# Attention output projection moved from a stage after the loop over head pairs into that loop, with GpSimd scaling and adding the parts

## The diff under test

- Each pair's output is projected in the next pair's loop: the sums are copied to SBUF by ScalarE and transposed by TensorE, VectorE takes the reciprocal of 16 values per partition and multiplies it by the gate, TensorE projects the unscaled output, each head by itself, in two calls of eight matmuls, and ScalarE copies each call's two banks to SBUF. GpSimd then scales these parts and adds them to `x`, in eight operations at eight tiles. For the last pair VectorE does scaling and adding straight from PSUM.
- The trip of the outputs through DRAM and the stage `join_heads` are gone. The bias is added in the first pair, and the ternary weights are made in the last pair.
- In `prepare`, VectorE rounds the context ahead of the query, and GpSimd waits for the context's own transfers and no longer for the rounded copy.
- An entry moves from the third to the first tile of each chunk.

```diff
@@ -164,9 +164,11 @@
             pool.memset(g.one_row[DH:DH + 1, :].bitcast(F32), 1.0).then_inc(consts, 1)
             step = chain(pool, dc_step)
             pool.wait_ge(consts, 6)
-            pool.wait_ge(ctx_ready, 1)
+            pool.wait_ge(ctx_in[0], 16)
             for c in range(KCH):
                 at, width = c * BANK, chunk_width(c)
+                if at + width > half:
+                    pool.wait_ge(ctx_in[1], 16)
                 if c == 0:
                     step(pool.tensor_copy(diff[:, 0:P], g.ctxT[:, 0:P]))
                 first = max(at, P)
...
@@ -190,15 +192,15 @@
             dve.tensor_copy(wk_r[:, :], wk[:, :]).then_inc(wk_ready, 1)
             dve.wait_ge(turned, 1)
             dve.tensor_copy(xnT[:, :].rearrange("p (b n) -> p b n", b=2), banks[:, 0:2, :]).then_inc(xnT_ready, 1)
-            dve.wait_ge(q_ready, 1)
-            dve.tensor_copy(g.q_hi[:, :], q[:, :]).then_inc(q_hi_ready, 1)
-            dve.wait_ge(q_hi_ready, 1)
-            dve.tensor_tensor(g.q_lo[:, :], q[:, :], g.q_hi[:, :].bitcast(F32), ALU.subtract)
             dve.wait_ge(ctx_in[0], 16)
             dve.tensor_copy(g.ctx_r[:, 0:half], g.ctxT[:, 0:half])
             dve.wait_ge(ctx_in[1], 16)
             dve.tensor_copy(g.ctx_tail[:, :], g.ctxT[:, TILES * P:NK])
             dve.tensor_copy(g.ctx_r[:, half:NK], g.ctxT[:, half:NK]).then_inc(ctx_ready, 1)
+            dve.wait_ge(q_ready, 1)
+            dve.tensor_copy(g.q_hi[:, :], q[:, :]).then_inc(q_hi_ready, 1)
+            dve.wait_ge(q_hi_ready, 1)
+            dve.tensor_tensor(g.q_lo[:, :], q[:, :], g.q_hi[:, :].bitcast(F32), ALU.subtract)
             for e in range(QT * SPANS):
                 d, blk = divmod(e, QT)
                 dve.wait_ge(risen, e + 1)
...
@@ -1101,7 +1094,7 @@
         return (ENTRIES, None, None) if i == 0 else (None, None, None)
     if b > CHUNKS:
         return None, None, None
-    return ((None, 8 * b, None), (8 * b + 1, 8 * b + 2, None), (8 * b + 3, 8 * b + 4, 8 * b + 5),
+    return ((None, 8 * b, 8 * b + 1), (8 * b + 2, 8 * b + 3, None), (8 * b + 4, 8 * b + 5, None),
             (8 * b + 6, 8 * b + 7, None))[i]
...
@@ -1117,11 +1110,18 @@
         return "last", p + 1
     if i == 1 and b == 0 and p > 0:
         return "sums", p - 1
-    if i == 1 and b == 2 and p > 0:
-        return "spread", p - 1
+    if t == 3 and p > 0:
+        return "turn", p - 1
+    if t in (5, 15) and p > 0:
+        return "out", p - 1, t // 10
+    if i == 1 and b == 6 and not more:
+        return ("size",)
     if i == 1 and b == 5 and p + 2 < PAIRS:
         return "q", p + 2, 0
     return None
+
+
+ADD_TILES = {7: (0, 0), 8: (0, 1), 9: (0, 2), 11: (0, 3), 16: (1, 0), 17: (1, 1), 20: (1, 2), 24: (1, 3)}
 def pass_of(e, head):
...
@@ -1175,11 +1175,12 @@
             entry(p + 1, third)
             work = side_work(p, t)
             if work is not None:
-                event(work, **{"scalar" if work[0] == "last" else "vector": 1})
+                event(work, **{"scalar" if work[0] in ("last", "sums", "out") else "vector": 1})
                 if work[0] == "q":
                     event(("q", p + 2, 1), vector=1)
-    event(("sums", PAIRS - 1), vector=1)
-    event(("spread", PAIRS - 1), vector=1)
+    event(("sums", PAIRS - 1), scalar=1)
+    event(("turn", PAIRS - 1), vector=1)
+    event(("out", PAIRS - 1, 0), vector=1)
     return full, before, after
...
@@ -1224,15 +1225,24 @@
         v = sb("v", [P, VRING, 4, P])
         p_ring = sb("p_ring", [P, RING, NQ])
         den = sb("den", [P, 2, 2, NQ])
-        o_raw, inverse = sb("o_raw", [P, 2, BANK]), sb("inverse", [P, BANK])
+        o_raw, inverse = sb("o_raw", [P, 2, BANK]), sb("inverse", [P, 4, 4])
+        size, bound = sb("size", [P, 2]), sb("bound", [P, 2, 2])
         banks = core.psum("banks_d", [P, 8, BANK], ctx)
         s_banks, o_banks, aux = banks[:, 0:4, :], banks[:, 4:6, :], banks[:, 6:8, :]
         v_in = [core.sem(f"v_in{i}") for i in range(VRING)]
         block = ctx.enter_context(nc.Block())
+
+        def totals(p):
+
+            return den[:, p % 2, 0, 0:BANK]
+
+        def y_part(p):
+
+            return den[:, p % 2, 1, :].rearrange("p (b n) -> p b n", b=2)
         def group(p, n):
...
@@ -1255,22 +1265,35 @@
                         sp.dma_start(v[:, ci % VRING, 0:2, :], g.v_dram[4 * c:4 * c + 2, :, cols].rearrange("t k d -> k t d"))\
                             .then_inc(v_in[ci % VRING], 16)
                         sp.dma_start(v[0:TAIL, ci % VRING, 2, :], g.v_dram[TILES, 0:TAIL, cols]).then_inc(v_in[ci % VRING], 16)
-                    if p > 0 and c == 5:
-                        sp.wait_ge(aux_dve, after["spread", p - 1][1])
-                        sp.dma_start(g.o_dram[p - 1], o_raw[:, :, :].rearrange("p h n -> p (h n)")).then_inc(g.o_out, 16)
-            sp.wait_ge(aux_dve, after["spread", PAIRS - 1][1])
-            sp.dma_start(g.o_dram[PAIRS - 1], o_raw[:, :, :].rearrange("p h n -> p (h n)")).then_inc(g.o_out, 16)
         @block.gpsimd
         def _(pool):
+            def add_out(p, h, step):
+
+                pool.wait_ge(aux_act, after["out", p, h][0])
+                pool.wait_ge(inverted, p + 1)
+                pool.wait_ge(bias_added, 1)
+                if p or h or step:
+                    pool.wait_ge(x_added, 8 * p + 4 * h + step)
+                head = step // 2
+                y = y_part(p)[:, head, :].rearrange("p (i n) -> p i n", i=4)
+                if step % 2 == 0:
+                    pool.tensor_tensor(y, y, inverse[:, :, 2 * h + head:2 * h + head + 1].to_broadcast([P, 4, P]), ALU.mult)\
+                        .then_inc(x_added, 1)
+                else:
+                    x = g.x[:, 4 * h:4 * h + 4, :]
+                    pool.tensor_tensor(x, x, y, ALU.add).then_inc(x_added, 1)
+
             for p in range(PAIRS):
                 for n in range(GROUPS):
                     G, t, h, ci, keys = group(p, n)
+                    if p > 0 and h == 0 and t - 1 in ADD_TILES:
+                        add_out(p - 1, *ADD_TILES[t - 1])
                     acc, new = den[0:keys, p % 2, h, SPLIT:NQ], p_ring[0:keys, G % RING, SPLIT:NQ]
                     pool.wait_ge(p_ready, G + 1)
                     if t == 0:
                         if p >= 2:
-                            pool.wait_ge(aux_full, full["sums", p - 2])
+                            pool.wait_ge(x_added, 8 * (p - 2) + 8)
                         pool.tensor_copy(acc, new).then_inc(den_pool, 1)
                     else:
                         pool.wait_ge(den_pool, G - 1)
...
@@ -1384,13 +1407,41 @@
                                          den[:, p % 2, h, head * BANK:(head + 1) * BANK], start=True, stop=True)
                 last.then_inc(aux_full, 1)
-            def spread(p):
-                aux_free("spread", p)
-                pe.wait_ge(inverted, 4 * p + 4)
-                for h in range(HALVES):
-                    last = pe.matmul(aux[:, h, :], g.select[:, h, :], inverse[:, :], start=True, stop=True)
+            def turn_sums(p):
+
+                aux_free("turn", p)
+                for i in range(4):
+                    last = pe.transpose(aux[:, 0, i * P:(i + 1) * P], totals(p)[:, i * P:(i + 1) * P], g.ident[:, :])
                 last.then_inc(aux_full, 1)
+            def out_project(p, h):
+
+                aux_free("out", p, h)
+                pe.wait_ge(o_copied, 2 * p + 1 + h)
+                for i in range(4):
+                    for head in range(2):
+                        rows = slice(head * DH, (head + 1) * DH)
+                        last = pe.matmul(aux[:, head, i * P:(i + 1) * P], o_raw[rows, h, i * P:(i + 1) * P],
+                                         g.w_out[rows, p, :], start=True, stop=True)
+                last.then_inc(aux_full, 1)
+
+            def out_last():
+
+                pe.wait_ge(p_ready, GROUPS * PAIRS)
+                pe.wait_ge(o_copied, 2 * PAIRS)
+                for i in range(4):
+                    for head in range(2):
+                        rows = slice(head * DH, (head + 1) * DH)
+                        last = pe.matmul(s_banks[:, head, i * P:(i + 1) * P], o_raw[rows, 1, i * P:(i + 1) * P],
+                                         g.w_out[rows, PAIRS - 1, :], start=True, stop=True, skip_group_check=True)
+                last.then_inc(s_ready, 1)
+
+            def add_sizes():
+                aux_free("size")
+                pe.wait_ge(size_ready, 2)
+                pe.matmul(aux[:, 0, 0:2], g.ones[:, :], size[:, :], start=True, stop=True).then_inc(aux_full, 1)
+
+            pe.wait_ge(g.last_in, 16 * len(g.last_loads))
             project(0, 0)
             for h in range(HALVES):
                 scores(0, h)
...
@@ -1418,13 +1469,19 @@
                             project_last(p + 1)
                         if work[0] == "sums":
                             add_up(p - 1)
-                        if work[0] == "spread":
```

(190 more changed lines are left out.)

5 lines of the change are left out of this document (2 added, 3 removed).

## What the kernel has to compute

```python
# layer 1 attention: 16 heads of 64
xn = _layernorm(x, ln_gamma, ln_beta)
q = (xn @ w_q).reshape(B, SQ, NUM_HEADS, DIM_HEAD)
k, v = jnp.split(context @ w_kv, 2, axis=-1)          # then split into heads
scores = jnp.einsum('bqhd,bkhd->bhqk', q * SCALE, k)
attn = jax.nn.softmax(scores, axis=-1)
out = jnp.einsum('bhqk,bkhd->bqhd', attn, v).reshape(B, SQ, INNER)
out = out @ w_out + b_out
return out * jnp.tanh(gate[0])                          # added to x

# ternary weights of the layer 1 feed-forward
scale = jnp.maximum(jnp.mean(jnp.abs(w)), 1e-08)
w_t = jnp.clip(jnp.round(w / scale), -1.0, 1.0)
return w + jax.lax.stop_gradient(w_t - w)
```

## Baseline

| | before |
|---|---|
| time, median of 3 (lowest to highest) | 2394.97 us (2390.13 to 2395.66) |
| the profiled execution's own time | 2395.56 us |
| its span in the profile | 2393.5 us |
| mean granted TensorE clock | 0.981 |
| PE busy | 2296.4 us (96%) |
| DVE (VectorE) busy | 1771.7 us (74%) |
| ACT (ScalarE) busy | 1582.6 us (66%) |
| POOL (GpSimd) busy | 1024.8 us (43%) |

### One profiled run, no edit

The page is one execution under the profiler, slowest core; times in us unless marked ns, Lnnn a source line. Parts: engine busy times, 40 slices in busy tenths (PEclk is TensorE's granted clock), DMA queues, the critical chain, the costliest instruction groups (busy, mean ns, idle before and its releaser), DMA issues. The chain is left out here.

```text
span 2393.5 us, 37986 instructions
## 1 busy us (share of the span) xinstructions
PE 2296.4 (96%) x12683; PEld 1231.0 (51%) x12683; DVE 1771.7 (74%) x3226; ACT 1582.6 (66%) x2243; POOL 1024.8 (43%) x901
## 2 busy tenths in 40 slices
PE   6899798989999999999999999999999999999996
PEld 3788695544444444444444444444444444444445
DVE  6788415768887888788888887888788788876663
ACT  5676336867776777677767776776777677765551
POOL 5100120015454545444554454455445445457880
PEclk9999899989999999999999999999999999999997
DMA  2000215420000000000000000000000000000002
GB/s 71 1 1 1 65 36 191 181 102 18 14 12 19 23 14 17 14 27 14 12 19 23 14 17 14 23 19 12 14 28 14 16 23 14 17 14 28 18 8 88
DMA packets 81757, 75.07 MB, mean 31 GB/s; under 512 B 4856, under 2 KB 65048, under 8 KB 81184
## 3 DMA queue, kind: packets, MB, share of 16 engines
q1 hardware_dynamic: 81568, 72.67, 9.2%
HBM read 41.71 MB, written 30.95 MB: 30 GB/s over the span
## 5 line engine op out<-in xcount | busy, mean ns | idle before, releaser
L1277 POOL TENSOR_TENSOR den<-den,p_ring 128x416 f32<-128x416 f32 (+1 forms) x800 | 948.0, 1188 | 826.3 <-ACT p_ring L1438 826.3
L1438 ACT ACTIVATE p_ring<-banks_d 128x1024 f32<-128x1024 f32 (+1 forms) x816 | 827.7, 1023 | 145.4 <-PE banks_d L1298 114.4
L1546 DVE TENSOR_TENSOR den<-den,p_ring 128x608 f32<-128x608 f32 (+1 forms) x800 | 823.7, 1040 | 39.5 <-ACT p_ring L1438 35.1
L1312 PE MATMUL banks_d<-p_ring,v 128*64 128x512 f32 (+1 forms) x3264 | 827.1, 610 | 0.0
L1522 DVE CUSTOM_DVE_ANT_0 rise<-banks_d,rise 128x512 f32<-128x512 f32 x672 | 462.1, 688 | 244.5 <-PE banks_d L1335 240.9
L1448 ACT ACTIVATE rise<-banks_d 128x512 f32<-128x512 f32 x672 | 401.0, 597 | 232.1 <-PE banks_d L1335 231.5
L1298 PE MATMUL banks_d<-q,kk 64*128 64x512 f32 x3264 | 533.3, 402 | 0.0
L1298 PEld LDWEIGHTS banks_d<-q,kk 64*128 64x128 f32 x3264 | 300.1, 186 | 99.5 <-ACT p_ring L1438 29.2
L1312 PEld LDWEIGHTS banks_d<-p_ring,v 128*64 128x64 f32 (+1 forms) x3264 | 182.8, 135 | 320.5 <-issue 239.2
L1298 PE MATMUL banks_d<-q,kl 64*128 64x512 f32 x1632 | 327.3, 391 | 0.0
L1335 PE MATMUL banks_d<-ahead,q 64*128 64x512 f32 x1344 | 306.3, 445 | 6.4 <-DVE q L1535 3.0
(11 more groups left out here) (257 smaller groups left out, 2223.5 us busy)
## 6 DMA issues: line engine op xcount, KB each, us to landing
v_scratch<-v_stage SPq DMA_DIRECT2D x100, 256.0 KB, 2.0
v<-v_scratch SPq DMA_DIRECT2D x96, 256.0 KB
o_scratch<-o_raw SPq DMA_DIRECT2D x8, 512.0 KB, 4.0
o_all<-o_scratch SPq DMA_DIRECT2D x8, 512.0 KB, 7.4
up<-in_c_fc SPq DMA_DIRECT2D x8, 256.0 KB, 2.7
down<-in_c_proj SPq DMA_DIRECT2D x8, 256.0 KB, 3.1
ctxT<-in_ctxT SPq DMA_DIRECT2D x1, 1602.0 KB, 11.4
ctxT<-in_ctxT SPq DMA_DIRECT2D x1, 1600.0 KB, 7.9
```

The costliest lines, as they stand in the source:

```text
L1277: pool.tensor_tensor(acc, acc, new, ALU.add).then_inc(den_pool, 1)
L1312: last = pe.matmul(o_banks[rows, h, :], v[0:keys, ci % VRING, t % 4, rows], p_ring[0:keys, G % RING, head * BANK:(head + 1) * BANK], start ...
L1438: act.activation(p_ring[0:keys, G % RING, :].rearrange("p (b n) -> p b n", b=2), s_banks[0:keys, 2 * h:2 * h + 2, :], ACT.Exp, scale=scale ...
L1546: dve.tensor_tensor(acc, acc, new, ALU.add).then_inc(den_vector, 1)
```

## Measured

About level: a run takes 0.34% less time than it did.

The changed kernel takes 2385.52 us (median of 4, 2383.68 to 2387.62); the kernel before takes 2395.15 us (median of 4) beside it. The ratio is 0.9966, 95% interval 0.9953 to 0.9979: faster by 0.34%, some 8 to 10 us. The two profiled spans differ by 11.5 us (2393.5 and 2382.0).

A forecast was written before the change was run, and what follows sets the result against it. TensorE, without a gap in the loop, was taken to pay its added work in full; -6.7 (start) - 21.5 (end) + 9 + 3 + 5 (loop) = -11 us, so 2384 us, range 2373 to 2399.

The forecast's parts named there:

- The start: Before the loop: GpSimd starts once the context has landed, the first-maxima search with the query at about 22.8 us; gain 6.7 us.
- The end: From last sums to residual, 34.5 us: only sums, copy, transposes, reciprocal, projection and additions remain, estimated 13 us; gain 21.5 us.
- TensorE's and ScalarE's added work in the loop: Seven pairs: projections and transposes less the 1.98 us spread, 9 us; waits for two ScalarE copies, 3 us.
- GpSimd's work in the middle pairs: Loop before the last pair: no term in the sum; only the slower case charged it, 2.5 us in every pair.
- the way to a slower kernel: Loop: halves not overlapping, 3.7 us a pair, and GpSimd's 64 operations delaying exponentials, 2.5 us each; 2409 us; slower, chance 0.13.
- The moved entry: Loop, an entry moved between tiles of each chunk: the count of matmuls stays, so it costs nothing.
- The last pair: Last pair of the loop: GpSimd, at 148.0 of 179 us, takes eight more operations and VectorE the ternary weights; 5 us.

## Looking back

### Why the prediction was right in the total, and which steps were off

The main cause of the measured gain: the stage behind the loop over head pairs is nearly gone. From the last sums of the denominators to the feed-forward it took 34.9 us before and takes 8.9 us now, 26.0 us less, and the way to the loop became 7.1 us shorter, while the loop itself became 21.2 us longer. That is 11.5 us in the profiles and 8 to 10 in the times. The 26.0 us are read from the two traces; no run puts the old stage back. The forecast was 11 us, 2384 us for a measured 2385.5. Of the loop's growth its sum left out the largest part; that the total came out so close is luck. A tile below is one of the 51 steps of at most 128 keys that a pair of heads takes.

- **The start: right.** GpSimd was to begin with the context's transfer and the search for the first maxima with the query, 6.7 us earlier. In the profile the search began 5.5 us earlier and the loop 7.1 us; in five more profiles of kernels with the same start the loop began 5.8 to 6.8 us earlier. With only this part put back the loop began at 515.5 us, as before, and the ratio to the kernel before rose from 0.9966 to 0.9988.
- **The end: right in kind, 4.5 us too small.** What remains behind the last sums was put at 13 us and takes 8.6, of which VectorE's sixteen additions are 4.5 us and eight projection matmuls 1.16 us. The 13 us were not divided, so which part was too high stays open. The clock is one difference to the old stage: the new matmuls there ran at the full granted clock, while the four records of the old spread of the reciprocals had run at 0.50, 3.75 us where the loop had 1.98.
- **TensorE's and ScalarE's added work in the loop: too large.** Forecast was 12 us over seven pairs, 9 for matmuls and 3 for waits at the shared banks. The four tiles with this work (3, 5, 9 and 15) together grew by 1.2 us in each of six pairs and 1.3 in the last, 8.3 us in all. A projection record takes 0.073 us and not 0.085, and the waits at the two copies (0.3 us each) replace that at the old spread (0.5 us).
- **GpSimd's work in the middle pairs: missing from the sum, 13 us.** The sum charged it only in the last pair. Elsewhere the forecast named it only as part of the way to a slower kernel, 2.5 us in every pair, with 64 operations (there are 56, eight in each of seven pairs) that would hold back the exponentials through the ring of four buffers. The size is near the measured one, 2.2 us in each of six pairs, but the way is another. With the same operations of GpSimd cut to one column in 128, tiles 7, 19 and 23 lost 2.17 us in each of six pairs and the kernel took 2372.4 us; with two of the eight moved by one tile it took 2373.4 us. GpSimd's scaling or adding runs into the very sums that VectorE must finish before it can split the keys of a new chunk, and TensorE waits for the split.
- **The moved entry: "nothing", measured -3.3 us.** An entry is a product that ScalarE and VectorE fold into the next pair's row maxima. The number of matmuls is the same, as the forecast said. But with three entries in one tile, VectorE's sum ran beside GpSimd's and took 1.27 us in place of 0.79, and the shared bank came free 0.13 us later in the next tile. With the old order put back, pairs 0 to 6 took 3.3 us longer without their last tiles, and the ratio rose from 0.9966 to 0.9980.
- **The last pair: 5 us forecast for GpSimd and the ternary weights, 4.2 measured, for the weights and not for GpSimd.** The pair grew by 5.5 us, 1.3 of which are the matmuls and copies above. The rest is nearly all in tiles 25, 27 and 28 (4.0 us), and with the chain of ternary operations moved behind the loop 3.6 of them were gone: a stop of TensorE of 1.69 us, and a granted clock of 0.67 in the 5.2 us behind it, which costs 1.7 us more. GpSimd's operations cost nothing in that stop: with them cut to one column the stop was 1.69 us too.
- **The bias**, added by VectorE in the first pair's second tile, cost 1.6 us, which the sum left out. In tile 2 of six pairs 0.44 us each went away, 2.6 us in all, where VectorE's old copy and reciprocals of the sums had stood. Both are read from the tiles and not tested.

So the total came out close because 13 us of collisions and 1.6 of the bias, both missed, were offset by 4.5 us at the end, 3.7 us of overstated work of TensorE and ScalarE, 3.3 us of the entries, 2.6 us in tile 2 and about 1 us in the last pair. What is left over is under 1 us; the loop's lead-in (-1.8 us) and the tiles at the seams between pairs (+1.5 us) nearly cancel here, and differ from run to run.

### What to carry to other kernels

When TensorE has no gap in the loop, work is not free elsewhere by being on an idle engine: ask in which tile each added operation of GpSimd lands and what VectorE owes TensorE in that tile. Put such operations right behind the handover (here, the split of a chunk's keys: two operations moved by one tile gave 11.4 us in the loop), and compare interval by interval: a cost that repeats in the same tile of every pair is found so, while the page only shows GpSimd busy at 48%. A chain that ends the kernel is worth moving into the loop even when the loop is full: here 26.0 us were gained for some 8 us of net TensorE and ScalarE work; of the other costs, 13 us of collisions, 11.4 were a matter of place.

### What the runs showed of the hardware

- **VectorE and GpSimd hold each other up in two-input operations on SBUF.** VectorE's 608-column sum takes 0.79 us alone; started 0.6 us into GpSimd's 1.60 us scaling it took 1.63 us and ended 0.64 us after GpSimd's end. GpSimd's 416-column sum takes 1.07 us alone, and 1.67 us in the last pair of the kernel before, where it starts 0.05 us behind VectorE's. The Trainium skill, "SBUF — State Buffer", section "SBUF: two separate sides", says that the pair of ports that the two share is an exclusive lock held for the whole instruction, against which a two-input operation of VectorE waits for a GpSimd operation that reads SBUF; the 0.64 us behind GpSimd's end, most of the 0.79 that the sum takes alone, agree.
- **The granted clock falls at some seams between pairs.** Windows of the changed kernel around the start of pair 5 (length and busy us by engine, granted clock, DMA share, GB/s):

```profile
core 0: us, PE busy (x) PEld busy (x) DVE busy (x) ACT busy (x) POOL busy (x), PEclk, DMA share, GB/s
1676.00:1680.60 4.60, 4.60 (x24) 1.74 (x22) 2.43 (x4) 2.63 (x3) 1.37 (x2) 1.00 0.01 4
1680.60:1685.10 4.50, 4.50 (x20) 3.17 (x18) 0.69 (x1) 2.67 (x4) 0.00 (x0) 0.62 0.20 58
1685.10:1690.00 4.90, 4.90 (x29) 2.20 (x30) 2.99 (x7) 3.88 (x7) 2.26 (x3) 1.00 0.00 0
```

A granted clock of 0.62 between the two levels of 1.2 and 2.4 GHz means that TensorE ran at 1.2 GHz for part of the second window. In the window before it had been busy throughout, at the end with eight records of the last tile, which has only four keys; the tile takes 6.3 us and not 4.8. Three of the seven seams of this run are long in this way, the others are not. The seven seams summed to 36.2 us in the profile before, 37.7 after, 41.8 with the old order of entries and 34.2 with two of GpSimd's operations later, so profiled spans are to be compared without that tile where the question is of a few us.
- **A short stop can cost twice its length.** In the last pair TensorE stood still for 1.69 us while VectorE caught up after making the ternary weights, and the 5.2 us behind the stop had a granted clock of 0.67, another 1.7 us. It does not always follow: with the projections of the other pairs left out the same stop of 1.70 us was there, the 5.2 us behind it had the full clock, and the two tiles around it took 1.6 us less.
